# A CIN tower on one NeuronCore: VectorE's wide operations one step later, another order of the first banks, and 48 matmuls ahead of the first tile

## Chip, core and metric

The kernel runs on one core of one Trainium2 chip. The metric is the device time of one execution in microseconds; the median of three runs of the kernel before is 1737.9 us (1737.83 to 1738.03).

## What is computed

A recommendation tower: 32 embedding rows are gathered for each of 1024 samples, two CIN layers (outer products over the fields, contracted with a filter, ReLU, sums over the embedding's 32 columns) follow, and then three small dense layers.

```python
e = stack([tbl_f[ids[:, f]] for f in range(32)], axis=1)      # (1024, 32 fields, 32 dims)
x0 = prev = e
for W in (filter_0, filter_1):                                # (1, 1024, 128), (1, 4096, 128)
    z = einsum('bhd,bmd->bhmd', x0, prev)
    cur = relu(einsum('bpd,pn->bnd', z.reshape(b, h * m, d), W[0]))
    prev = cur; outs.append(cur)
z = sum(concatenate(outs, axis=1), axis=-1)                   # (1024, 256)
h = relu(concatenate([z, dense_ctx], axis=1) @ W_top1 + b_top1)
h = relu(h @ W_top2 + b_top2)
y = h @ W_top3
```

## The kernel before

**Tiles, slots, steps.** The batch is cut into 8 blocks of 128 samples. A tile is 4 of the 32 embedding columns of one block, so there are 64 tiles; each tile holds four slots `g` (one embedding column each). The second layer needs in every slot eight products of 128x128 by 128x512 (`product`), each made of three matmuls (lines 605, 606, 607), because the operands are split in a high and a low part. Four of the eight banks go to ScalarE (`for_act`, two PSUM banks in a ring) and four to VectorE (`for_dve`, three PSUM banks in a ring). A tile so has 16 **steps**, numbered 0 to 15: in step s TensorE makes one bank for ScalarE, which belongs to the slot two further on (`A_LEAD = 2`), and one for VectorE.

**ScalarE** scales each of its banks in four instructions (`scale_bank`, line 361) into `scaled`, and GpSimd adds the 16 scaled parts of a slot in three adds (`fold_products`, lines 267, 270, 275). **VectorE** takes its banks in four multiply-adds each (`multiply_add`, line 520); the first two of a slot start from GpSimd's `fold`, and the last slot's result is merged and summed (lines 526, 539). Here they are called the four adds of a bank.

**Wide operations.** Between these, VectorE prepares the first layer of tile t + 2: five products `z1` of x with its shifted replicas (`z1_chunk`, line 475), the low parts (`z1_low`, line 481, and `half_low`, line 487), and for tile t + 1 the low part of the first layer's result (`p_low`, line 492) and its sum (`sum1`, lines 501 and 504). Each stands behind the third add of the bank of the step that a table names, and the fourth add of that bank follows it. ScalarE has its own places (`place_r`, `z1_high`, `half_high`, `relu1`), each behind the four scalings of a step. TensorE's first-layer matmuls `l1` stand behind the second product of their step: `L1_AT = {9: 2, 11: 3, 13: 0, 15: 4}` and `L1_END = {1: 1}` for the tile before; chunk 4 is `half_hl` (line 589).

**Order and waits.** Every engine runs in the order in which its program is written. TensorE waits for ScalarE to have taken the bank two before (`a_taken`), for VectorE to have finished the bank three before (`mac`), and at step 8 for `p_low` of the next tile, because `for_act` is two slots ahead there:

```python
if n >= D_RING:
    pe.wait_ge(mac, H_BANK * (n - D_RING + 1))
```

**The start.** GpSimd gathers 32 rows of block 0 and `EARLY` = 22 of block 1 ahead of its first fold. VectorE turns x, SyncE stores it to DRAM (`store_x`) and reads it back six times per tile as replicas `x_rep`. ScalarE then places tile 0's x in PSUM (`place_r(0)`), the first layer of tile 0 runs, `relu1(0)` and `p_low(0)` follow, and TensorE's first products start. ScalarE's next instruction is `place_r(1)`, which waits for tile 1's replicas; the first `scale_bank` stands behind it. TensorE makes eight banks for ScalarE (slots 0 and 1) with tile 1's `l1` between, before its loop over slots starts.

Of the kernel before, what the change touches and what calls it, by code (L numbers as in the profile page):

```python
# [16 lines left out]
N1 = 128  # L17
# [11 lines left out]
A_BANKS = 4  # L29
D_BANKS = BANKS - A_BANKS  # L30
A_LEAD = 2
A_UNITS = A_BANKS * H_BANK
EARLY = 22
MACS = D_BANKS * H_BANK

S_CHUNK = P // FIELDS
# [4 lines left out]
SPLIT = 2  # L41
# [10 lines left out]
D_RING, D_AT = 3, 5  # L52
# [6 lines left out]
L1_AT = {9: 2, 11: 3, 13: 0, 15: 4}  # L59
L1_END = {1: 1}  # L60
L1_ORDER = (2, 3, 0, 4, 1)
P_AT, SUM1_AT = 4, 5
Z1_AT = {2: 0, 3: 2, 6: 3, 8: 4, 9: 1}
Z1_ORDER = (0, 2, 3, 4, 1)
LOW_AT = 14
HI_AT = {5: 0, 12: 1}
LOW_AFTER = {2: 0}
HALF_HIGH_AT, HALF_AT = 10, 12
R_AT, RELU_AT = 0, 3
TURN_AT = 10  # L70
SUM2_AT = 8


def build_dlrm(nc, ctx_t, ids, tables, w_top1, b_top1, w_top2, b_top2, w_top3, filt0, filt0_t, mask0, filt1, ident, out):
    es = ExitStack()
    with es:
# [18 lines left out]
        w0_hi = sb("w0_hi", [P, SPLIT, N1], F32R)  # L95
# [93 lines left out]
        STORES = 2  # L189
# [126 lines left out]
        def _(act):  # L316
# [9 lines left out]
            def place_r(t):  # L326
                wait_replica(act, t, 0)
                if t >= 1:
                    act.wait_ge(z1_ready, Z1_OPS * t)
                if t > SPLIT_FROM:  # L330
                    act.wait_ge(z1_lo_dve, t - SPLIT_FROM)
                nc.scalar.activation(ps[:, R_BANK, :], x_rep[:, t % 2, 0, :], ACT.Copy).then_inc(r_ready, 1)  # L332
# [22 lines left out]
            def scale_bank(g, c):  # L355
                n = A_BANKS * g + c
                act.wait_ge(ya_ready, n + 1)
                if c == 0 and g >= 3:
                    act.wait_ge(folded, g - 2)
                for j in range(H_BANK):  # L360
                    one = nc.scalar.activation(scaled[:, g % 3, H_BANK * c + j, :],  # L361
                                               ps[:, A_AT + n % A_RING, j * N2:(j + 1) * N2], ACT.Copy,
                                               scale=field_scalar(g, H_BANK * c + j))
                one.then_inc(a_taken, 1)
# [8 lines left out]
            place_r(0)  # L373
            half_high(0)
            relu1(0)
            place_r(1)
            for g in range(A_LEAD):
                for c in range(A_BANKS):
                    scale_bank(g, c)
                if g == 0:  # L380
                    half_high(1)
            place_r(2)
# [193 lines left out]
        def _(pe):  # L576
# [63 lines left out]
            def turn_sum2(k):  # L640
# [2 lines left out]
                pe.wait_ge(sum1_done, min(T_BLOCK * (k + 1) + 2, TILES))  # L643
                nc.tensor.transpose(s2_ps, sum2_rows[:, k % 2, :], eye[:]).then_inc(s2_turned, 1)

            pe.wait_ge(w0_lo_ready, 2)
            for n in L1_ORDER:
                l1(0, n)
            pe.wait_ge(w1_lo_ready, 1)
            between = dict(zip((2, 4, 5, 6), L1_AT.values()))  # L650
            for n in range(A_LEAD * A_BANKS):
                for_act(n // A_BANKS, n % A_BANKS)
                if n in between:
                    l1(1, between[n])
            for g in range(SLOTS):
                t, dd = g // D_TILE, g % D_TILE
                for c in range(A_BANKS):
                    step = A_BANKS * dd + c
                    if g + A_LEAD < SLOTS:
                        for_act(g + A_LEAD, c)  # L660
                    for_dve(g, c)
                    if step in L1_END and t + 1 < TILES:
                        l1(t + 1, L1_END[step])
                    if step == SUM2_AT and t % T_BLOCK == 0 and t:
                        turn_sum2(block_of(t) - 1)
                    if step in L1_AT and t + 2 < TILES:
                        l1(t + 2, L1_AT[step])
                    if g >= SLOTS - A_LEAD and c == 3:
                        t1(0, g - (SLOTS - A_LEAD))
# [73 lines left out]
```

## Time and profile before

| | before |
|---|---|
| median of three runs | 1737.9 us |
| the profiled execution, its own time | 1738.2 us |
| its span | 1736.4 us |
| TensorE matmul busy | 1671.1 us, 96% |
| VectorE busy | 1583.6 us, 91% |
| GpSimd busy | 1494.4 us, 86% |
| ScalarE busy | 1312.0 us, 76% |

The profile is one execution. Matmuls overlap in it (the next starts while the last one drains), so TensorE's pace is read from the distance between the starts of instructions, and not from their durations. "PEld" are TensorE's weight loads, which run one instruction ahead of the matmuls. A row of the timeline shows the idle time just ahead of an instruction, and what ended it, in brackets.

### The profile page before, as it was taken

How to read it: one execution, taken by the hardware profiler on the slowest of the kernel's cores; microseconds unless marked ns; L12 is line 12 of the kernel's file. 1: busy time of each engine (PE TensorE's matmuls, PEld its weight loads, DVE VectorE, ACT ScalarE, POOL GpSimd, SP SyncE). 2: the span in 40 equal slices, each digit the busy share in tenths (PEclk: the TensorE clock that was granted, in tenths of full speed). 3: DMA queues.
4: the chain of work that ended last, by engine and by line, in shares of the span. 5: the costliest groups of instructions: out<-in, count | busy, mean ns of one | idle time of the engine just before them, and what ended most of it. 6: DMA issues, size and time to landing. Idle time of an engine off the chain costs nothing.

```text
span 1736.4 us, 27883 instructions
## 1 busy us (share of the span) xinstructions
PE 1671.1 (96%) x6932; PEld 1294.7 (75%) x6932; DVE 1583.6 (91%) x5222; ACT 1312.0 (76%) x4440; POOL 1494.4 (86%) x1106
## 2 busy tenths in 40 slices
PE   0599999999999999999999999999999999999999
PEld 0377777777777777777777777777777777777784
DVE  0599999999999999999999999999999999999992
ACT  1478777877787877787787788788777778878872
POOL 7897899999999999999999999998999987777771
PEclk9999999999999999999999999999999999999999
DMA  4521221222122122122212212212221211221000
GB/s 113 170 82 41 82 82 54 71 79 74 55 82 81 41 85 82 56 69 82 73 53 82 79 46 82 82 56 65 85 74 51 82 59 61 79 80 57 20 1 1
DMA packets 84374, 119.52 MB, mean 69 GB/s; under 512 B 13201, under 2 KB 34321, under 8 KB 84082
## 3 DMA queue, kind: packets, MB, share of 16 engines
q1 hardware_dynamic: 75586, 112.73, 20.3%
q0 software_dynamic: 8192, 4.21, 1.6%
q8 instruction: 55, 0.90, 0.2%
q14 instruction: 109, 0.89, 0.2%
q10 hardware_dynamic: 432, 0.79, 0.1%
HBM read 109.29 MB, written 8.39 MB: 68 GB/s over the span
## 4 chain that ended last, share of the span: by engine, by line
PE 95%; POOL 2%; DMA 1%; issue 1%; DVE 1%; SPq 0%; ACT 0%; DVEq 0%
PE ps L605 27%; PE ps L607 27%; PE ps L606 27%; PE ps L598 6%; POOL emb L260 2%; PE ps L593 2%; PE ps L592 2%; PE ps L595 2%; PE ps L589 1%; PE ps L679 1%; DMA x_by_field<-x_t 1%; DVE acc L520 0%; PE ps L637 0%; PE ps L638 0%; DMA x_rep<-x_by_field 0%
## 5 line engine op out<-in xcount | busy, mean ns | idle before, releaser
L361 ACT ACTIVATE scaled<-ps,emb 128x128 f32<-128x128 f32 x4096 | 1174.6, 378 | 333.4 <-PE ps L607 327.5
L520 DVE SCALAR_TENSOR_TENSOR acc<-ps,emb,acc 128x128 f32<-128x128 f32 x3328 | 953.3, 342 | 47.3 <-PE ps L607 44.8
L605 PE MATMUL ps<-w_lo,p_hi 128*128 128x512 f32 x2048 | 860.7, 420 | 5.8 <-ACT scaled L361 3.5
L607 PE MATMUL ps<-w_hi,p_lo 128*128 128x512 f32 x2048 | 803.1, 392 | 0.0
L606 PE MATMUL ps<-w_hi,p_hi 128*128 128x512 f32 x2048 | 800.8, 391 | 0.0
L267 POOL TENSOR_TENSOR scaled<-scaled 128x1024 f32<-128x1024 f32 x256 | 616.2, 2407 | 115.1 <-ACT scaled L361 112.6
L605 PEld LDWEIGHTS ps<-w_lo,p_hi 128*128 128x128 f32 x2048 | 384.6, 188 | 137.2 <-issue 31.3
L606 PEld LDWEIGHTS ps<-w_hi,p_hi 128*128 128x128 f32 x2048 | 384.8, 188 | 107.6 <-issue 30.4
L607 PEld LDWEIGHTS ps<-w_hi,p_lo 128*128 128x128 f32 x2048 | 384.4, 188 | 85.7
L270 POOL TENSOR_TENSOR scaled<-scaled 128x512 f32<-128x512 f32 x256 | 349.8, 1366 | 20.1
L260 POOL DMA_INDIRECT emb<-table,ids_sb x256 | 249.0, 973 | 50.0 <-issue 21.1
L275 POOL TENSOR_TENSOR fold<-scaled 128x256 f32<-128x256 f32 x256 | 192.8, 753 | 20.1
L598 PE MATMUL ps<-z,w_in 128*128 128x512 f32 x264 | 136.3, 600 | 57.3 <-DVE z L475 57.3
L475 DVE TENSOR_TENSOR z<-ps,x_rep 128x512 f32<-128x512 f32 x258 | 175.2, 681 | 6.0 <-ACT ps L332 3.4
L520 DVE SCALAR_TENSOR_TENSOR acc<-ps,emb,fold 128x128 f32<-128x128 f32 x512 | 154.6, 344 | 18.7 <-PE ps L607 15.9
L598 PEld LDWEIGHTS ps<-z,w_in 128*128 128x128 f32 x264 | 50.3, 191 | 70.8 <-issue 58.3
L520 DVE SCALAR_TENSOR_TENSOR ps<-ps,emb,acc 128x128 f32<-128x128 f32 x256 | 89.8, 351 | 0.0
L280 POOL TENSOR_TENSOR z_lo<-z,z_hi 128x512 fp32r<-128x512 f32 x62 | 80.0, 1291 | 0.0
L487 DVE TENSOR_TENSOR half_hl<-z,half_hl 64x512 fp32r<-64x512 f32 x64 | 71.6, 1118 | 4.3 <-ACT half_hl L347 2.3
L526 DVE TENSOR_TENSOR ps<-ps,acc 128x128 f32<-128x128 f32 x256 | 74.2, 290 | 0.0
L539 DVE SCALAR_TENSOR_TENSOR sum_rows<-ps,sum_rows 128x128 f32<-128x128 f32 x248 | 69.6, 281 | 0.0
L332 ACT ACTIVATE ps<-x_rep 128x512 f32<-128x512 f32 x64 | 39.7, 620 | 35.0 <-DMA x_rep<-x_by_field 35.0
(55 smaller groups left out, 703.5 us busy)
## 6 DMA issues: line engine op xcount, KB each, us to landing
x_rep<-x_by_field SPq DMA_DIRECT2D x381, 256.0 KB, 3.8
x_by_field<-x_t SPq DMA_DIRECT2D x128, 64.0 KB
emb<-table,ids_sb POOLq DMA_INDIRECT x256, 2.4
scaled<-filt SPq DMA_DIRECT2D x1, 2048.0 KB, 13.0
t_w<-w_top SPq DMA_DIRECT2D x2, 512.0 KB, 11.0
x_rep<-x_by_field ACTq DMA_DIRECT2D x3, 256.0 KB, 5.8
w_in<-filt SPq DMA_DIRECT2D x1, 384.0 KB, 3.9
w_in<-filt_t SPq DMA_DIRECT2D x1, 384.0 KB, 4.0
```

The lines of the kernel that those rows point to most:

```text
L260: nc.gpsimd.indirect_dma_start(emb[:, k % 3, f, :], None, tables[f], bass.IndirectOffsetOnAxis(ids_sb[:, k, f:f + 1].bitcast(U32), 0)).the ...
L267: nc.gpsimd.tensor_tensor(scaled[:, s, 0:8, :], scaled[:, s, 0:8, :], scaled[:, s, 8:16, :], ALU.add).then_inc(halved, 1)
L270: nc.gpsimd.tensor_tensor(scaled[:, s, 0:4, :], scaled[:, s, 0:4, :], scaled[:, s, 4:8, :], ALU.add).then_inc(halved, 1)
L275: nc.gpsimd.tensor_tensor(fold[:, s, :, :], scaled[:, s, 0:2, :], scaled[:, s, 2:4, :], ALU.add).then_inc(folded, 1)
L280: nc.gpsimd.tensor_tensor(z1_lo[:, n, :], z1[:, n, :], z1_hi[:, n, :].bitcast(F32), ALU.subtract).then_inc(z1_lo_pool, 1)
L361: one = nc.scalar.activation(scaled[:, g % 3, H_BANK * c + j, :], ps[:, A_AT + n % A_RING, j * N2:(j + 1) * N2], ACT.Copy, scale=field_sca ...
L475: nc.vector.tensor_tensor(to, by_group(x_ps), by_group(x_rep[:, t % 2, 1 + n, :]), ALU.mult).then_inc(z1_ready, 1)
L520: nc.vector.scalar_tensor_tensor(to, ps[:, D_AT + n % D_RING, j * N2:(j + 1) * N2], field_scalar(g, H_BANK * (A_BANKS + c) + j), before, A ...
L598: last = nc.tensor.matmul(to, w0_in[:, 0, n, :], z1[:, n, :], start=first, stop=done)
L605: nc.tensor.matmul(to, p_hi[:, t % 2, cols], w1_lo[:, c, :], start=True, stop=False)
L606: nc.tensor.matmul(to, p_hi[:, t % 2, cols], w1_hi[:, c, :], start=False, stop=False)
L607: return nc.tensor.matmul(to, p_lo[:, t % 2, cols], w1_hi[:, c, :], start=False, stop=True)
```

## The change

Nine numbers of VectorE's and ScalarE's tables move up by one step: `p_low` from 4 to 5, `sum1` from 5 to 6, the `z1` chunks of steps 6, 8 and 9 to 7, 9 and 10, `z1_low` from 14 to 15, `half_low` from 12 to 13, the turn of x from 10 to 11; on ScalarE `z1_high` of chunk 1 from 12 to 13, `half_high` from 10 to 11, `place_r` from 0 to 1. TensorE's places stay.

At the start `place_r(1)` moves behind the first two `scale_bank`, TensorE makes VectorE's first three banks between ScalarE's second to fourth bank (`FIRST_D`), tile 1's `l1` chunks stand two, one, one and one banks later, GpSimd gathers two rows less ahead of its first fold, and 48 matmuls of 256 columns, whose result nobody reads, are put ahead of the first `l1`; they wait for the first stored x.

```diff
+FIRST_D = (1, 2, 3)
+WARM = 48
-EARLY = 22
+EARLY = 20
...
-P_AT, SUM1_AT = 4, 5
-Z1_AT = {2: 0, 3: 2, 6: 3, 8: 4, 9: 1}
+P_AT, SUM1_AT = 5, 6
+Z1_AT = {2: 0, 3: 2, 7: 3, 9: 4, 10: 1}
...
             relu1(0)
-            place_r(1)
             for g in range(A_LEAD):
                 for c in range(A_BANKS):
                     scale_bank(g, c)
+                    if g == 0 and c == 1:
+                        place_r(1)
...
             pe.wait_ge(w0_lo_ready, 2)
+            pe.wait_ge(x_stored, 16 * STORES)
+            for n in range(WARM):
+                nc.tensor.matmul(ps[:, D_AT, 0:SPLIT * N1], w0_hi[:, 0, :], w0_hi[:].rearrange("p c n -> p (c n)"),
+                                 start=True, stop=True)
             for n in L1_ORDER:
                 l1(0, n)
             pe.wait_ge(w1_lo_ready, 1)
-            between = dict(zip((2, 4, 5, 6), L1_AT.values()))
+            between = dict(zip((4, 5, 6, 7), L1_AT.values()))
             for n in range(A_LEAD * A_BANKS):
                 for_act(n // A_BANKS, n % A_BANKS)
+                if n in FIRST_D:
+                    for_dve(0, FIRST_D.index(n))
                 if n in between:
                     l1(1, between[n])
...
-                    for_dve(g, c)
+                    if g or c >= D_RING:
+                        for_dve(g, c)
```

VectorE's queue in the second tile of the loop, before, from the slot's first bank (step 4) on; L526 is the merge, L539 the slot's sum, L492 `p_low`, L504 `sum1`, L475 a `z1` chunk:

```order
L520 SCALAR_TENSOR_TENSOR acc<-ps,emb,fold 128x128 x2
L526 TENSOR_TENSOR ps<-ps,acc 128x128
L520 SCALAR_TENSOR_TENSOR acc<-ps,emb,acc 128x128
L492 SCALAR_TENSOR_TENSOR p_lo<-ps,p_hi 128x512
L520 SCALAR_TENSOR_TENSOR acc<-ps,emb,acc 128x128
L539 SCALAR_TENSOR_TENSOR sum2_rows<-ps,sum2_rows 128x128
L520 SCALAR_TENSOR_TENSOR acc<-ps,emb,acc 128x128 x3
L504 SCALAR_TENSOR_TENSOR sum1_wide<-ps,sum1_wide 128x512
L520 SCALAR_TENSOR_TENSOR acc<-ps,emb,acc 128x128 x4
L475 TENSOR_TENSOR z1<-ps,x_rep 128x4x4x32
L520 SCALAR_TENSOR_TENSOR acc<-ps,emb,acc 128x128 x4
```

The same place of the changed kernel, whose lines are numbered three higher:

```order
L523 SCALAR_TENSOR_TENSOR acc<-ps,emb,fold 128x128 x2
L529 TENSOR_TENSOR ps<-ps,acc 128x128
L523 SCALAR_TENSOR_TENSOR acc<-ps,emb,acc 128x128 x2
L542 SCALAR_TENSOR_TENSOR sum2_rows<-ps,sum2_rows 128x128
L523 SCALAR_TENSOR_TENSOR acc<-ps,emb,acc 128x128 x3
L495 SCALAR_TENSOR_TENSOR p_lo<-ps,p_hi 128x512
L523 SCALAR_TENSOR_TENSOR acc<-ps,emb,acc 128x128 x4
L507 SCALAR_TENSOR_TENSOR sum1_wide<-ps,sum1_wide 128x512
L523 SCALAR_TENSOR_TENSOR acc<-ps,emb,acc 128x128 x4
L478 TENSOR_TENSOR z1<-ps,x_rep 128x4x4x32
```

The slot's first bank now holds no wide operation, and `p_low`, `sum1` and the `z1` chunk each follow four adds later.

ScalarE's queue at the start, before, from tile 0's `place_r` on (L332 is `place_r`, L353 `relu1`):

```order
L332 ACTIVATE ps<-x_rep 128x512
L347 ACTIVATE half_hl<-z1 128x512
L353 ACTIVATE p_hi<-ps 128x512
L332 ACTIVATE ps<-x_rep 128x512
L361 ACTIVATE scaled<-ps,emb 128x128 x16
L347 ACTIVATE half_hl<-z1 128x512
```

And in the changed kernel (two lines further down):

```order
L334 ACTIVATE ps<-x_rep 128x512
L349 ACTIVATE half_hl<-z1 128x512
L355 ACTIVATE p_hi<-ps 128x512
L363 ACTIVATE scaled<-ps,emb 128x128 x8
L334 ACTIVATE ps<-x_rep 128x512
L363 ACTIVATE scaled<-ps,emb 128x128 x8
L349 ACTIVATE half_hl<-z1 128x512
```

Eight scalings, which are two banks, now stand ahead of the second `place_r`.

## Rows read from the trace of the kernel before

**Rows 1.** The page, chain of work that ended last, shares of the span by engine.

```profile
PE 95%; POOL 2%; DMA 1%; issue 1%; DVE 1%; SPq 0%; ACT 0%; DVEq 0%
```

**Rows 2.** Busy time by stretch: from:to, length; PE, PEld, DVE, ACT, POOL; clock, DMA.

```profile
64.40:80.20 15.80, 12.15 (x44) 8.12 (x45) 4.53 (x8) 11.95 (x43) 12.96 (x13) 1.00 0.57 174
80.20:103.40 23.20, 22.76 (x92) 16.78 (x91) 22.37 (x68) 17.55 (x62) 22.13 (x16) 1.00 0.44 138
131.00:335.00 204.00, 204.00 (x858) 160.10 (x857) 196.86 (x653) 162.01 (x554) 180.88 (x133) 1.00 0.22 70
```

**Rows 3.** Waits between 130 and 1560 us, 56 tiles: us in total, times, longest.

```profile
PEld ps L605 <- DVE acc L520: 16.2, 56, 0.4
```

**Rows 4.** Timeline of TensorE's matmuls around step 9 of one tile: start, duration.

```profile
525.51 0.39 PE L606 MATMUL ps<-w_hi,p_hi 128*128 128x512 f32 x1
525.74 0.39 PE L607 MATMUL ps<-w_hi,p_lo 128*128 128x512 f32 x1
526.00 0.50 PE L605 MATMUL ps<-w_lo,p_hi 128*128 128x512 f32 x1
526.34 0.40 PE L606 MATMUL ps<-w_hi,p_hi 128*128 128x512 f32 x1
```

**Rows 5.** Timeline of weight loads: step 9 with a transposed sum, and a step 15.

```profile
500.48 0.19 PEld L605 LDWEIGHTS ps<-w_lo,p_hi 128*128 128x128 f32 x1 [0.18 <-DVE acc L520]
...
511.79 0.19 PEld L589 LDWEIGHTS ps<-half_hl,w_lhh 128*128 128x128 f32 x1
```

**Rows 6.** Timeline of VectorE in the same tile, steps 2 to 7.

```profile
517.30 0.87 DVE L520 SCALAR_TENSOR_TENSOR acc<-ps,emb,acc 128x128 f32<-128x128 f32 x3 [0.64 <-PE ps L607]
...
520.58 0.60 DVE L520 SCALAR_TENSOR_TENSOR acc<-ps,emb,fold 128x128 f32<-128x128 f32 x2
...
522.60 0.86 DVE L520 SCALAR_TENSOR_TENSOR acc<-ps,emb,acc 128x128 f32<-128x128 f32 x3
523.38 0.68 DVE L504 SCALAR_TENSOR_TENSOR sum_wide<-ps,sum_wide 128x512 f32<-128x512 f32 x1
...
525.61 1.11 DVE L520 SCALAR_TENSOR_TENSOR acc<-ps,emb,acc 128x128 f32<-128x128 f32 x4
```

**Rows 7.** Timeline of all engines at the start, up to the third product.

```profile
49.91 2.16 ACTq L205 DMA_DIRECT2D x_rep<-x_by_field x3
...
57.26 4.67 PE L598 MATMUL ps<-z,w_in 128*128 128x512 f32 x6 [57.26 <-DVE z L475]
...
59.10 0.34 PEld L598 LDWEIGHTS ps<-z,w_in 128*128 128x128 f32 x1 [0.34 <-issue]
...
59.95 0.34 PEld L598 LDWEIGHTS ps<-z,w_in 128*128 128x128 f32 x1 [0.52 <-DVE z L475]
...
64.49 0.19 PEld L605 LDWEIGHTS ps<-w_lo,p_hi 128*128 128x128 f32 x1 [2.30 <-issue]
...
67.70 0.60 ACT L332 ACTIVATE ps<-x_rep 128x512 f32<-128x512 f32 x1 [4.05 <-DMA x_rep<-x_by_field]
...
68.24 3.32 ACT L361 ACTIVATE scaled<-ps,emb 128x128 f32<-128x128 f32 x12
...
69.41 0.50 PE L605 MATMUL ps<-w_lo,p_hi 128*128 128x512 f32 x1 [3.27 <-ACT scaled L361]
```

**Rows 8.** Stretch around the landing of the third tile's replicas, columns as in rows 2.

```profile
77.50:78.00 0.50, 0.50 (x3) 0.40 (x3) 0.00 (x0) 0.50 (x3) 0.42 (x2) 1.00 0.06 16
```

**Rows 9.** Timeline of all engines: first fold, first adds, step 2 of the loop.

```profile
75.29 2.42 POOL L267 TENSOR_TENSOR scaled<-scaled 128x1024 f32<-128x1024 f32 x1
...
80.01 0.61 DVE L520 SCALAR_TENSOR_TENSOR acc<-ps,emb,fold 128x128 f32<-128x128 f32 x2 [5.63 <-PE ps L607]
...
80.27 0.19 PEld L605 LDWEIGHTS ps<-w_lo,p_hi 128*128 128x128 f32 x1 [0.24 <-issue]
```

**Rows 10.** Timeline of all engines around `half_low` of the loop's first tile.

```profile
99.43 2.41 POOL L267 TENSOR_TENSOR scaled<-scaled 128x1024 f32<-128x1024 f32 x1
99.55 2.86 DVE L487 TENSOR_TENSOR half_hl<-z,half_hl 64x512 fp32r<-64x512 f32 x1
```

More of the change, by code:

```diff
@@ L61 @@
 L1_ORDER = (2, 3, 0, 4, 1)
-P_AT, SUM1_AT = 4, 5
-Z1_AT = {2: 0, 3: 2, 6: 3, 8: 4, 9: 1}
+P_AT, SUM1_AT = 5, 6
+Z1_AT = {2: 0, 3: 2, 7: 3, 9: 4, 10: 1}
 Z1_ORDER = (0, 2, 3, 4, 1)
-LOW_AT = 14
-HI_AT = {5: 0, 12: 1}
+LOW_AT = 15
+HI_AT = {5: 0, 13: 1}
 LOW_AFTER = {2: 0}
-HALF_HIGH_AT, HALF_AT = 10, 12
-R_AT, RELU_AT = 0, 3
-TURN_AT = 10
+HALF_HIGH_AT, HALF_AT = 11, 13
+R_AT, RELU_AT = 1, 3
+TURN_AT = 11
 SUM2_AT = 8
```

## The prediction, made before the changed kernel was run

> **What bounds the kernel now.** I read the chain of waits first. It is 95% TensorE, with 2% of GpSimd's gathers ahead of it [rows 1]: after the start-up the time is TensorE's work plus whatever makes it pause. The second view is busy time by stretch. In the steady part 858 matmul records fit in 204 us, 4.21 per us; in the first stretch, 64.4 to 80.2 us, only 44 fit in 15.8 us, which is 10.5 us of work at the steady pace, so 5.3 us are holes; in the next 23.2 us there are 92, worth 21.9 us, so another 1.3 us are lost [rows 2]. The third view is the waits of the steady part: TensorE's weight load waits for VectorE once in each tile, 56 times in 56 tiles, 16.2 us in total or 0.29 us each [rows 3]. Nothing else stops TensorE there. So there are two places where time can be had: one wait per tile, and the start.
>
> **What the wait per tile really costs.** The 0.29 us are the load's idle time. The matmuls' starts tell TensorE's own loss: the normal distance is 0.23 us (525.51 to 525.74), and at the wait two distances are 0.26 and 0.34 us [rows 4]. With the exact normal pace of about 0.227 that is 0.60 less 0.454, or 0.146 us; the load that waits normally runs one matmul ahead, and that hides the rest. I take 0.146, with 0.29 as the far end.
>
> **The tables moved by one step.** The wait is step 9's bank for VectorE, which needs the bank of step 6 finished. VectorE starts step 2 at 517.30, after 0.64 us of waiting for TensorE, so its timing is tied to TensorE's there. Then steps 2 to 6 each hold a wide operation. Single costs, start to start [rows 6]: three adds take 0.78 (522.60 to 523.38), so an add 0.26; a wide operation adds 0.60; the slot's first bank has merge and sum besides, 2.02 in all (520.58 to 522.60). The fourth add of step 6 starts at 525.61 and ends some 0.34 later, and TensorE's load comes at 526.00.
> With the change the slot's first bank has no wide operation: step 5 starts at 522.60 - 0.60 = 522.00, and so the fourth add of step 6 starts at 525.01 and ends near 525.35. The load of step 9 would come at 525.74 without a wait. 0.35 us are to spare and the wait goes.
> What is late next? **p_low** now starts at 522.00 + 0.78 = 522.78 and ends at 523.46. TensorE needs it for step 8's bank for ScalarE, whose load stands three products, nine matmuls of 0.227, ahead of 525.74, at 523.70. 0.24 us are to spare, the thinnest of the new margins; the load's lead gives about 0.1 more. Step 8's bank for VectorE (524.38) needs step 5, whose last add now ends at about 523.72: 0.66 to spare. The `z1` chunk of step 7 ends at 526.75 and its `l1` starts after 529; chunks 9 and 10 leave three and a half steps, some 5 us, to `half_high` and `z1_high`, which moved as far. `place_r` behind step 1 finds ScalarE idle: it waits for TensorE there anyhow. GpSimd loses nothing: it is busy 180.9 of 204 us [rows 2].
> **half_low** moves from 508.5 to about 509.7 (fourth add and sum 0.45, three adds 0.78), and TensorE wants its result at 511.79 [rows 5]. Undisturbed it ends at 510.4. It can be held: in the loop's first tile it took 2.86 us, from just after the start of GpSimd's 2.41 us add to after its end [rows 10]. It has 1.3 us for such a hold.
> One more point lowers the sum. Every eighth tile holds a transposed sum as extra work for TensorE; its wait is 0.18 instead of 0.30 [rows 5], so this work is now hidden in the wait and would come out: there I count 0.03 gained. Tiles with the full pattern: 53 of the 60 behind the transient. **53 x 0.146 + 7 x 0.03 = 7.9 us.** The ends are 0 (the next wait takes all) and 60 x 0.29 = 17.4.
>
> **The start, order of banks.** Before, ScalarE stands at `place_r(1)` until 67.70, when the replicas land, and the first two banks are scaled from 68.24 on; TensorE, which had its first product at 64.49, stops 3.27 us until 69.41 [rows 7]. The replicas' landing does not depend on anything that is changed. Now ScalarE scales the first bank when it is there, 1.1 us after its first load, 65.6, and the second until 67.7, just ahead of `place_r(1)`; TensorE fills the time with VectorE's first three banks, 0.68 each, which are work of the loop. From 68.3 the queues run on: the fourth scaled bank is done at 70.4, `half_high(1)` after the fourth `z1` chunk, near 71.4, and bank by bank of 1.05 TensorE reaches step 0 of the loop at 75.0 and step 1 at 76.2. Then ScalarE meets `place_r(2)`: tile 2's replicas still keep the DMA queues busy until about 77.5 [rows 8]. So the next scaled bank is done at 79.1, and TensorE's step 2 starts at 79.2 against 80.27 [rows 9], with one VectorE bank more behind it (0.68): 1.7 us ahead. A ring of two banks costs up to 0.4 again behind that. Left: 1.5.
> Two gathers less ahead of the first fold start it at 75.29 - 2.5 = 72.8; VectorE's first adds, which followed it at 80.01 [rows 9], start at 77.4, and so VectorE is 2.6 us ahead of its old schedule and TensorE needs none of the waits that cost 1.3 us in the loop's first tile. The two gathers are made between later folds, where GpSimd keeps pace (one slot takes it about 5.7 us with a gather, TensorE 6.4). I take 1.5 + 1.3, with some 0.2 of the second tile's, as **3.0 us**; the ends are 1.0 and 4.5.
>
> **The 48 matmuls.** They start when x is stored, at 49.9 [rows 7]. The profile prints full clock there, but two passes of 512 columns of tile 0's first layer were 0.85 apart (59.10 to 59.95), 0.425 per pass, against 0.227 later: the slower of the two levels, 1.2 GHz. [...] But ScalarE waits for the replicas until 67.7 in any case, and by the sum above it has its two banks scaled just then without this help: worth 0 to 0.3. [...] I count 0.
>
> **Sum.** 1738.2 (profiled) - 7.9 - 3.0 = 1727.3; the median lies 0.3 below the profiled execution: **1727.0 us**, 0.6% faster.
>
> **Rivals.**
> A, the forecast: 1722 to 1731. Chance 0.60.
> B, the next wait takes the tile's gain: p_low's 0.24 us margin is worked out from single costs of 0.01 us precision over ten instructions, and if it fails TensorE waits one step earlier instead. Then only the start is gained: 1738.2 - 3.0 - 0.3 = 1734.9. For it: one step moved later is all that p_low gets. Against it: VectorE restarts at step 2 right behind TensorE in each tile. 0.14, and I call it "same".
> C, more than counted: the whole 0.29 us per tile, 17.4 in total, with the start: 1717.5. Steady matmuls are 0.227 apart in some stretches and 0.231 in others, for which I see no cause, and this could move too. 0.12.
> D, the start gives nothing, because the 48 matmuls overrun or tile 2's replicas bind fully: 1738.2 - 7.9 - 0.3 = 1730.0. 0.08.
> E, slower: half_low meets GpSimd's 2.41 us add in the steady part as it did once [rows 10]. It then ends at 509.7 + 2.86 = 512.56 and TensorE's matmul of step 15 is 0.8 us late. It decides from a hold of 1.3 us on. In every second tile that is 0.4 per tile; 60 x (0.4 - 0.146) = +15 us, less 3 of the start: 1750. Against it: of GpSimd's adds only the longest can hold it so long, and it would have to have started less than 1.1 us before. 0.06. The Trainium skill ("SBUF — State Buffer", section "SBUF: two separate sides") says that VectorE operations with two SBUF inputs and GpSimd's operations share a pair of ports as an exclusive lock for the whole instruction; the trace agrees with its 2.86 us, and by that rule a later place of half_low is as good or as bad as GpSimd's phase at that moment, no better for lying further apart.
>
> **Numbers.** Faster by over 0.2% (below 1734.4; less can't be told from no change here): A, C, D, 0.80. Same: B, 0.14. Slower: E, 0.06. Range 1719 to 1735: it leaves out E and most of C's far end.
>
> **What would show it.** The tile's period (204 us hold 858 records, 107 per tile: 25.5 us) should be 0.13 to 0.15 shorter, by the distance between `half_hl` matmuls; the row of waits of TensorE's load for VectorE in the steady part should be gone or under 3 us; p_low should end ahead of step 8's first load by 0.2 us or more; `half_low` should stay under 2 us. At the start ScalarE's first scaling should stand ahead of 66 us and TensorE's step 2 near 79; if ScalarE's second place_r comes later than 67.8, the 48 matmuls overran. The prediction is wrong if a new wait of about 0.15 us per tile stands at step 8 or 15, or if the first tile of the loop still loses more than 1 us.

## The result, and the profile after

The changed kernel takes 1725.76 us (median of four runs, 1725.09 to 1725.99) against 1737.87 us: a ratio of 0.9931, 95% interval 0.9918 to 0.9944. The forecast was 1727.0 us. The profiled execution took 1725.09 us, its span is 1723.3 us, 13.1 us under that of before; 1.2 of these 13.1 us are gathers that ran faster, as shown below.

The page's busy times and chain of the changed kernel (lines of its code are numbered two or three higher):

```profile
PE 1668.6 (97%) x6980; PEld 1305.5 (76%) x6980; DVE 1575.1 (91%) x5222; ACT 1333.8 (77%) x4440; POOL 1490.0 (86%) x1106
PE 95%; POOL 4%; issue 1%; DVE 0%; DMA 0%; ACT 0%; POOLq 0%; DVEq 0%
```

The chain is still TensorE, as in [rows 1]. GpSimd's share has grown from 2% to 4%: its last gathers and the first fold now stand in the chain, which becomes important below.

Busy time by stretch, the same lengths as in [rows 2], the first two begun at the first product (columns: from:to, length, then busy us and instructions of PE, PEld, DVE, ACT, POOL, clock, DMA share, GB/s):

```profile
61.90:77.70 15.80, 14.13 (x50) 9.08 (x51) 5.68 (x13) 12.07 (x42) 13.24 (x13) 1.00 0.59 183
77.70:100.90 23.20, 23.04 (x96) 17.54 (x95) 22.30 (x74) 18.92 (x65) 21.93 (x17) 1.00 0.46 146
131.00:335.00 204.00, 204.00 (x863) 161.54 (x862) 196.92 (x657) 165.85 (x558) 184.13 (x136) 1.00 0.23 70
```

50 matmuls instead of 44 fit in the first 15.8 us, 96 instead of 92 in the next 23.2, 863 instead of 858 in 204 us. Both places of the forecast are there.

The waits between 130 and 1560 us, an excerpt, columns as in [rows 3]:

```profile
ACT scaled L363 <- PE ps L610: 263.0, 674, 1.1
DVE acc L523 <- PE ps L610: 49.1, 62, 0.9
PEld ps L608 <- issue: 26.8, 112, 0.2
```

TensorE's wait for VectorE, 16.2 us in [rows 3], is gone from this view altogether. ScalarE and VectorE wait for TensorE, and no row has TensorE waiting for another engine; its short idle times marked "issue" stood in the trace of before too, with the same 26.8 us.

TensorE's matmuls at step 9, the place of [rows 4] (start, duration):

```profile
518.90 0.39 PE L610 MATMUL ps<-w_hi,p_lo 128*128 128x512 f32 x1
519.13 0.39 PE L608 MATMUL ps<-w_lo,p_hi 128*128 128x512 f32 x1
519.36 0.39 PE L609 MATMUL ps<-w_hi,p_hi 128*128 128x512 f32 x1
```

0.23 us from start to start through the bank at 519.13, which is VectorE's bank of step 9; before there stood 0.26 and 0.34. The distance between two `half_hl` matmuls, called the period below, is 25.37 us in 53 of the 60 tiles behind the transient, against a median of 25.52 before, and 25.49 to 25.55 in the seven with a transposed sum. Over these 60 tiles it adds up to 1522.98 us instead of 1531.20: 8.2 us.

VectorE in the same tile, steps 2 to 7, with the weight load of `half_hl` that the times are counted from ahead of it, in a second fence:

```profile
510.47 0.87 DVE L523 SCALAR_TENSOR_TENSOR acc<-ps,emb,acc 128x128 f32<-128x128 f32 x3 [0.32 <-PE ps L610]
...
515.95 0.68 DVE L495 SCALAR_TENSOR_TENSOR p_lo<-ps,p_hi 128x512 fp32r<-128x512 f32 x1
516.55 1.11 DVE L523 SCALAR_TENSOR_TENSOR acc<-ps,emb,acc 128x128 f32<-128x128 f32 x4
517.58 0.68 DVE L507 SCALAR_TENSOR_TENSOR sum_wide<-ps,sum_wide 128x512 f32<-128x512 f32 x1
518.18 1.12 DVE L523 SCALAR_TENSOR_TENSOR acc<-ps,emb,acc 128x128 f32<-128x128 f32 x4
```

```profile
504.96 0.19 PEld L592 LDWEIGHTS ps<-half_hl,w_lhh 128*128 128x128 f32 x1
...
516.87 0.19 PEld L608 LDWEIGHTS ps<-w_lo,p_hi 128*128 128x128 f32 x1
```

`p_low` starts 515.95 - 504.96 = 10.99 us behind the load of `half_hl`; the prediction's 522.78 less 511.79 is 10.99 too. It ends at 516.63, and TensorE's load of step 8 stands at 516.87: 0.24 to spare, as worked out. The last add of step 6 starts at 518.18 and lasts 0.34, and step 9's load comes one matmul ahead of 519.13, near 518.90: it finds the bank free.

The start (timeline of all engines, excerpt):

```profile
48.69 2.16 ACTq L207 DMA_DIRECT2D x_rep<-x_by_field  x3
48.80 7.45 PE L653 MATMUL ps<-w_hi 128*128 128x256 f32 x48 [48.80 <-DMA x_by_field<-x_t]
62.99 2.18 ACT L363 ACTIVATE scaled<-ps,emb 128x128 f32<-128x128 f32 x8 [1.84 <-PE ps L610]
66.05 0.60 ACT L334 ACTIVATE ps<-x_rep 128x512 f32<-128x512 f32 x1 [0.88 <-DMA x_rep<-x_by_field]
71.69 2.40 POOL L269 TENSOR_TENSOR scaled<-scaled 128x1024 f32<-128x1024 f32 x1
75.49 0.60 ACT L334 ACTIVATE ps<-x_rep 128x512 f32<-128x512 f32 x1 [0.87 <-DMA x_rep<-x_by_field]
76.36 0.61 DVE L523 SCALAR_TENSOR_TENSOR acc<-ps,emb,fold 128x128 f32<-128x128 f32 x2 [5.80 <-POOL fold L277]
77.21 0.19 PEld L608 LDWEIGHTS ps<-w_lo,p_hi 128*128 128x128 f32 x1 [1.54 <-ACT scaled L363]
```

This execution has its x stored at 48.69 and not at 49.91: its gathers ran 1.2 us faster. The change does not touch this; the traces of the experiments have it between 48.5 and 49.7, and e1, which has the old start, at 48.76. So the start is compared from that row on. The first product comes 13.30 us behind it (14.58 before), step 2 of the loop 28.52 (30.36), VectorE's first add 27.67 (30.10), and the fourth `half_hl`, where the steady part begins, 75.51 (79.16): 3.65 us. With the 8.2 us of the tiles that is 11.9 of the measured 12.1 us; between the two traces, 1.2 + 3.65 + 8.2 is the whole 13.1.

### The profile page after: what moved, and what is told of

Its sections match the earlier page's. It is cut to its first block, busy times and chain, and to the rows that moved or that the text cites. A ratio compares the mean times of both kernels' runs of the same rounds, so it can differ in the third digit from the quotient of the medians.

```text
span 1723.3 us, 27980 instructions
## 1 busy us (share of the span) xinstructions
PE 1668.6 (97%) x6980; PEld 1305.5 (76%) x6980; DVE 1575.1 (91%) x5222; ACT 1333.8 (77%) x4440; POOL 1490.0 (86%) x1106
## 4 chain that ended last, share of the span: by engine, by line
PE 95%; POOL 4%; issue 1%; DVE 0%; DMA 0%; ACT 0%; POOLq 0%; DVEq 0%
PE ps L610 27%; PE ps L608 27%; PE ps L609 27%; PE ps L601 6%; POOL emb L262 3%; PE ps L596 2%; PE ps L595 2%; PE ps L598 2%; PE ps L592 1%; PE ps L690 1%; PE ps L640 0%; PE ps L641 0%; POOL scaled L269 0%; DVE acc L523 0%; PE ps L697 0%
## 5 line engine op out<-in xcount | busy, mean ns | idle before, releaser
L523 DVE SCALAR_TENSOR_TENSOR acc<-ps,emb,acc 128x128 f32<-128x128 f32 x3328 | 940.4, 340 | 55.7 <-PE ps L610 53.4
L272 POOL TENSOR_TENSOR scaled<-scaled 128x512 f32<-128x512 f32 x256 | 335.1, 1309 | 20.1
L277 POOL TENSOR_TENSOR fold<-scaled 128x256 f32<-128x256 f32 x256 | 203.3, 794 | 20.1
L490 DVE TENSOR_TENSOR half_hl<-z,half_hl 64x512 fp32r<-64x512 f32 x64 | 64.9, 1014 | 2.1
```

Source lines behind the costliest of these rows:

```text
L272: nc.gpsimd.tensor_tensor(scaled[:, s, 0:4, :], scaled[:, s, 0:4, :], scaled[:, s, 4:8, :], ALU.add).then_inc(halved, 1)
L277: nc.gpsimd.tensor_tensor(fold[:, s, :, :], scaled[:, s, 0:2, :], scaled[:, s, 2:4, :], ALU.add).then_inc(folded, 1)
L523: nc.vector.scalar_tensor_tensor(to, ps[:, D_AT + n % D_RING, j * N2:(j + 1) * N2], field_scalar(g, H_BANK * (A_BANKS + c) + j), before, A ...
```

## The experiments

The times of whole runs of one kernel lie up to 1.9 us apart. Part of this is the gathers, and part is TensorE's granted clock at the start (1.00 is 2.4 GHz, 0.50 is 1.2 GHz), of which more below. So each experiment is also read by three numbers of its trace: the tile's period, "start", the time from stored x (the first DMA row of ScalarE) to the fourth `half_hl`, and where needed a single wait. The start is from one execution each. It moves with the landing of the third tile's replicas, which in the new order came 26.2 to 27.7 us behind the stored x without any edit that should change it, so differences under about 0.5 us in that column tell nothing. The ratios are against executions of the kernel before that were taken alongside (medians 1738.08 to 1738.55), not against 1737.87. All diffs are against the changed kernel unless it says otherwise.

| | median us | ratio, 95% interval | period | start |
|---|---|---|---|---|
| before | 1737.87 | | 25.52 | 79.16 |
| changed | 1725.76 | 0.9931, 0.9918 to 0.9944 | 25.37 | 75.51 |
| e1 tables only | 1728.91 | 0.9948, 0.9934 to 0.9962 | 25.37 | 78.89 |
| e2 start only | 1734.86 | 0.9980, 0.9971 to 0.9989 | 25.52 | 76.66 |
| e5 one chunk | 1727.04 | 0.9933, 0.9919 to 0.9946 | 25.37 | 77.21 |
| e6 p_low later | 1775.82 (one run) | | 26.12 | 78.00 |
| e3 no 48 matmuls | 1725.93 | 0.9928, 0.9915 to 0.9942 | 25.37 | 75.64 |
| e4 22 rows early | 1728.55 | 0.9946, 0.9930 to 0.9961 | 25.37 | 78.02 |
| e11 no first banks | 1726.20 | 0.9934, 0.9919 to 0.9949 | 25.37 | 75.93 |
| e12 x ahead | 1728.69 | 0.9948, 0.9933 to 0.9963 | 25.37 | 78.13 |
| e9 third x later | 1725.76 | 0.9930, 0.9916 to 0.9943 | 25.37 | 75.80 |
| e7 half_low, one input | 1725.33 | 0.9929, 0.9914 to 0.9944 | 25.37 | 75.78 |
| e8 ScalarE busy | 1726.82 | 0.9935, 0.9920 to 0.9950 | 25.37 | 78.15 |
| e10 chunk at step 0 | 1724.53 | 0.9925, 0.9911 to 0.9938 | 25.35 | 75.46 |

**e1 and e2: each half of the change alone.** e1 is the kernel before with the new tables (`P_AT` to `TURN_AT`), e2 the changed kernel with the old ones.

> Theory: the two halves of the change are independent; the tables alone take away one wait of 0.15 us in each of 53 tiles (tile 25.37 instead of 25.52 us between half_hl matmuls) and little in the 7 tiles with a transposed sum, 8.2 us as the traces of before and after show it. So about 1729.7 us (ratio 0.9953), first product at the place it had before. Rival: the tile's gain is had only together with the new start (VectorE ahead from the first tile on): then the period is 25.52 and the time 1737.5.

> The start of the changed kernel with the old tables. Theory: 12.1 - 8.2 = 3.9 us gained, so about 1734.0 us (0.9978), the tile at 25.52 us with TensorE's one wait of 0.30 us per tile at step 9. Rival: the start's lead is given back in the first tiles, because VectorE's clustered wide operations make TensorE wait there again (it lost 1.3 us in the first tile before): then 1735.3.

The tables alone bring the period to 25.37 and the 60 tiles to 1522.98 us; the start alone leaves both where they were (25.52, TensorE's load waits 16.2 us for VectorE in the steady part again). The steady gain is the tables' in full. At the start e2 lies between its theory and its rival: of 3.65 us the new order gives 2.50 alone. In the loop's first tile of e2 two of TensorE's loads wait for VectorE again (timeline of weight loads, and below it VectorE's `half_low`):

```profile
88.59 0.19 PEld L608 LDWEIGHTS ps<-w_lo,p_hi 128*128 128x128 f32 x1 [0.41 <-DVE acc L523]
...
99.86 0.19 PEld L608 LDWEIGHTS ps<-w_lo,p_hi 128*128 128x128 f32 x1 [0.69 <-DVE acc L523]
```

```profile
96.58 2.84 DVE L490 TENSOR_TENSOR half_hl<-z,half_hl 64x512 fp32r<-64x512 f32 x1
```

The larger of the two waits is not the work of clustered wide operations: `half_low`, at its old place, took 2.84 us behind a GpSimd add, as the 2.86 of [rows 10], and VectorE's adds came late behind it. The matmuls lose 0.25 us there. Another 0.4 us of the shortfall is the third tile's replicas, which in this trace landed 0.4 us later behind the stored x than in that of the changed kernel.

The tables alone show 0.27 us of the start, but that trace holds something that the one of before does not. TensorE's load waited 4.1 us for ScalarE to take its first bank, and from 69.1 us on its granted clock was half for 3.4 us (busy time by stretch, clock third from the end; first e1, then e12, which comes below):

```profile
69.20:72.50 3.30, 3.30 (x8) 2.22 (x7) 0.78 (x2) 1.77 (x8) 2.39 (x4) 0.50 0.90 296
68.50:71.20 2.70, 2.68 (x6) 2.15 (x7) 2.02 (x4) 1.99 (x8) 2.09 (x3) 0.50 0.54 167
```

That 0.9 us of the 3.65 were had by both halves together only is therefore not shown. Executions of like clock say otherwise. Of the 15 executions of the kernel before beside e1 and e2, four had a mean clock of 1.000 (median 1737.6 us) and eleven of 0.998 or 0.999 (median 1738.9). All five of e1 were below 1.000 and are 10.0 us under the eleven; all eleven of e2 were at 1.000 and are 2.7 us under the four. Together that is 12.7 us, no less than the whole gain.

These clocks show something that the sum of the prediction did not have. With `place_r(1)` ahead of ScalarE's first bank (before, e1, e12), only 8 of 42 executions taken in the experiments kept a mean clock of 1.000. With it behind two banks, the changed kernel's four among them, 50 of 52 did. In the traces of the old order TensorE's load of the third product waits 3.7 to 4.1 us; in those of the new order no load behind the first layer waits over 2.3 us. A long stop does not settle it by itself: in the profiled execution of before the wait was 3.7 us and the clock stayed at 1.00. Where the clock fell, the kernel before was about 1.3 us slower (1738.9 against 1737.6).

**e5: one number of eleven.** (The change moves eleven table entries, eight of VectorE's and three of ScalarE's, not nine as the text ahead of the prediction counts.)

```diff
-P_AT, SUM1_AT = 5, 6
-Z1_AT = {2: 0, 3: 2, 7: 3, 9: 4, 10: 1}
+P_AT, SUM1_AT = 4, 5
+Z1_AT = {2: 0, 3: 2, 7: 3, 8: 4, 9: 1}
...
```

(with `LOW_AT`, `HI_AT`, `HALF_HIGH_AT`, `HALF_AT`, `R_AT` and `TURN_AT` as before too)

> The new start, the old tables, and one single number moved: the z1 chunk of step 6 goes to step 7. Theory: TensorE's wait hangs on the end of step 6's bank alone, so one wide operation (0.60 us) out of steps 2 to 6 gives all of the tile's gain: tile 25.37 us, time 1725.8 as the changed kernel, the wait for VectorE gone. Rival: spacing as such matters, and with p_low and sum1 still at 4 and 5 and chunks at 8 and 9 part of the wait stays: over 25.42 us per tile, 1729 or more.

The period is 25.37: one wide operation out of the five banks ahead of the wait gives all of the steady gain. Spacing as such is worth nothing there. In the first tile the other numbers are worth something: the start is 77.21 instead of 75.51, with loads waiting 0.99, 0.61 and 0.94 us for VectorE (timeline of weight loads, then VectorE's `half_low`):

```profile
85.80 0.19 PEld L608 LDWEIGHTS ps<-w_lo,p_hi 128*128 128x128 f32 x1 [0.99 <-DVE acc L523]
87.63 0.19 PEld L608 LDWEIGHTS ps<-w_lo,p_hi 128*128 128x128 f32 x1 [0.61 <-DVE acc L523]
100.53 0.19 PEld L608 LDWEIGHTS ps<-w_lo,p_hi 128*128 128x128 f32 x1 [0.94 <-DVE acc L523]
```

```profile
97.20 2.90 DVE L490 TENSOR_TENSOR half_hl<-z,half_hl 64x512 fp32r<-64x512 f32 x1
```

The matmuls stand 0.56, 0.17 and 0.51 us at these places. The last one is `half_low` at its old place again, 2.90 us long behind GpSimd's add. The first two are VectorE still catching up, and in this trace it began 0.7 us later behind the stored x (first add at 28.37 against 27.67). The trace is of the slowest of the five executions. So the expected 1725.8 was missed at the start, by 1.2 us in the median and 1.7 in the trace, and not in the tile.

**e6: the thinnest margin, crossed.**

```diff
-P_AT, SUM1_AT = 5, 6
-Z1_AT = {2: 0, 3: 2, 7: 3, 9: 4, 10: 1}
+P_AT, SUM1_AT = 6, 7
+Z1_AT = {2: 0, 3: 2, 8: 3, 9: 4, 10: 1}
```

> The changed kernel with p_low, sum1 and the z1 chunk of step 7 one more step later (6, 7, 8). It measures the margin of p_low. In the changed kernel p_low starts 10.99 us behind half_hl and ends at 11.67, and TensorE's load of step 8 stands at 11.91. One step later without a wide operation in step 5 moves it by four adds, 1.03 us, to an end of 12.70, so the load is 0.84 us late; the matmuls lose about 0.12 to 0.15 less, 0.70 us per tile: 61 x 0.70 = 43, about 1768 us, tile 26.07, the wait named p_low at step 8. Rival: VectorE's schedule gives with TensorE and the p_low wait is under 0.3 per tile, below 1744.

The waits of the steady part, and one of them in the timeline of weight loads:

```profile
PEld ps L608 <- DVE p_lo L495: 48.7, 55, 1.0
```

```profile
532.41 0.19 PEld L608 LDWEIGHTS ps<-w_lo,p_hi 128*128 128x128 f32 x1 [0.89 <-DVE p_lo L495]
```

The period is 26.12, 0.05 from the expected 26.07. The load waits 0.89 us and the matmuls lose 0.75. This is rival B of the prediction made real: one step more and the gain of 12 us is a loss of 38. The whole time was 8 us over the expected one. The full tiles explain 3 of it (0.05 each), the tiles with a transposed sum, which took 26.51 and more, another 2, and a start of 78.0 instead of 75.5 another 2.5.

**e3: the 48 matmuls.**

```diff
-            for n in range(WARM):
-                nc.tensor.matmul(ps[:, D_AT, 0:SPLIT * N1], w0_hi[:, 0, :], w0_hi[:].rearrange("p c n -> p (c n)"),
-                                 start=True, stop=True)
```

> The changed kernel without the 48 matmuls ahead of the first layer. Theory: tile 0's first layer is at the low clock again, the first product comes 1.3 us later, but ScalarE waits 0.88 us for tile 1's replicas behind its two banks, so only 0.4 us of the 1.3 reach the time: 1726.2 us. Rival one: the whole 1.3 us is lost, 1727.1. Rival two: nothing, 1725.8.

Timeline of weight loads and ScalarE at the first layer without them:

```profile
59.05 0.34 PEld L601 LDWEIGHTS ps<-z,w_in 128*128 128x128 f32 x1 [0.52 <-DVE z L478]
59.91 0.34 PEld L601 LDWEIGHTS ps<-z,w_in 128*128 128x128 f32 x1 [0.52 <-issue]
...
64.69 2.18 ACT L363 ACTIVATE scaled<-ps,emb 128x128 f32<-128x128 f32 x8 [1.84 <-PE ps L610]
66.71 0.66 ACT L334 ACTIVATE ps<-x_rep 128x512 f32<-128x512 f32 x1
```

The first layer is at 1.2 GHz again (0.86 for two passes, against 0.43 in the changed kernel) and the first product 1.0 us later. But ScalarE's `place_r(1)` now follows its two banks without a wait, and at 66.71 it stands 17.34 us behind the stored x, as with the 48 (17.36). Start 75.64 against 75.51: 0.13 us, so that rival two is right. The 48 matmuls do what they are for, and it is worth nothing measurable, because the replicas bind. How much they bring the first product forward is less sure than this pair says: without them it came 13.9 (e1), 14.3 (e3) and 14.6 us (before) behind the stored x, with them 13.2 to 13.9.

**e4, e11, e12: the parts of the new start, taken back one at a time.**

```diff
-EARLY = 20
+EARLY = 22
```

> The changed kernel with 22 rows of block 1 gathered ahead of GpSimd's first fold instead of 20. VectorE's first add then comes 2.5 us later (27.7 to 30.2 us behind the stored x). Theory: VectorE's lead is what spares TensorE its waits in the loop's first tile, so up to 1.3 us come back: 1726.3 to 1727.0 us. Rival: the lead is in TensorE's banks alone, and the time stays at 1725.8.

```diff
-FIRST_D = (1, 2, 3)
+FIRST_D = ()
...
-                    if g or c >= D_RING:
-                        for_dve(g, c)
+                    for_dve(g, c)
```

> The changed kernel, but VectorE's first three banks are back in the loop. They are 2.0 us of TensorE's work that now fill its waits for ScalarE. Theory: in the loop TensorE still waits for ScalarE there (1.54 and 0.50 us in the changed kernel), so the banks fill these waits instead and about 0.6 us of the 2.0 are lost: 1726.4. Rivals: all 2.0 (1727.8) or nothing.

```diff
             relu1(0)
+            place_r(1)
...
-                    if g == 0 and c == 1:
-                        place_r(1)
```

> The changed kernel with tile 1's x ahead of ScalarE's first bank again. Theory: ScalarE's two banks, 2.1 us, then stand behind the replicas' landing, and this is the larger part of the start's gain: 1.5 to 2.1 us lost, 1727.3 to 1727.9. Rival: the third tile's replicas, which land 9 us later, absorb it: under 0.5 us lost.

The two gathers cost 2.51 us of start, not the 1.3 at most that were expected: all of the 2.5 us that they take. The timeline of e4 shows how:

```profile
75.00 2.38 POOL L269 TENSOR_TENSOR scaled<-scaled 128x1024 f32<-128x1024 f32 x1
79.64 0.61 DVE L523 SCALAR_TENSOR_TENSOR acc<-ps,emb,fold 128x128 f32<-128x128 f32 x2 [8.62 <-POOL fold L277]
80.82 0.19 PEld L608 LDWEIGHTS ps<-w_lo,p_hi 128*128 128x128 f32 x1 [0.86 <-DVE acc L523]
...
88.71 0.19 PEld L608 LDWEIGHTS ps<-w_lo,p_hi 128*128 128x128 f32 x1 [1.04 <-DVE p_lo L495]
```

TensorE has its banks early, and then waits for VectorE, which waits for GpSimd's fold. The place of `place_r(1)` costs 2.62 us (e12), more than the 1.5 to 2.1 expected. There the first banks are scaled late, and then ScalarE waits for TensorE (ScalarE's rows):

```profile
66.81 0.60 ACT L334 ACTIVATE ps<-x_rep 128x512 f32<-128x512 f32 x1 [4.70 <-DMA x_rep<-x_by_field]
70.20 1.14 ACT L363 ACTIVATE scaled<-ps,emb 128x128 f32<-128x128 f32 x4 [0.71 <-PE ps L609]
72.22 1.14 ACT L363 ACTIVATE scaled<-ps,emb 128x128 f32<-128x128 f32 x4 [0.88 <-PE ps L609]
```

These two waits stand where TensorE's clock is half (the second row of the stretches under e2): the matmuls from 68.5 to 71.2 are 0.43 us apart instead of 0.23, some 1.2 us in all. So a part of the 2.62 us is the clock's and not the order's. All four executions of e12 had a mean clock below 1.000, and how large this part is stays open.

The costs do not add. The four parts taken back one at a time (e3, e4, e11, e12) cost 0.13 + 2.51 + 0.42 + 2.62 = 5.7 us; all taken back together, with the new tables kept, which is e1, cost 3.38 us (78.89 against 75.51; e1 also takes back the places of tile 1's `l1` chunks, which no run does alone). That is less than their sum and more than the largest. Two chains lead to the same point, one by ScalarE's banks and one by GpSimd's fold. They are not separate either: in e12 GpSimd's first fold itself waits 0.96 us for ScalarE and begins 24.0 us behind the stored x instead of 23.0. VectorE's three banks made ahead are worth nothing that could be shown (e11): 0.42 us, in a trace whose third replicas landed 0.5 us later; TensorE makes these banks in the loop's waits instead.

**e9: the same step once more.** `place_r(2)` behind two banks of slot 2 instead of ahead of them.

```diff
-            place_r(2)
             for g in range(SLOTS):
...
                         scale_bank(g + A_LEAD, c)
+                    if step == R_AT and t == 0:
+                        place_r(2)
```

> The changed kernel with tile 2's x placed behind the first two banks of slot 2, as tile 1's already is behind two of slot 0. In the changed kernel ScalarE waits 0.87 us for these replicas and TensorE's load waits 1.54 us for the bank behind it. Theory: both banks come some 1.4 us earlier and TensorE is 0.9 to 1.4 us ahead at the loop's first half_hl: about 1724.6 us. Rival: VectorE's z1 chunk of step 2 then waits for place_r, or GpSimd's fold is the next wait, and nothing is gained: 1725.8.

Nothing is gained (start 75.80). The 1.54 us wait for ScalarE's bank goes, but TensorE then waits 1.0 us for `p_low` and 0.7 for VectorE's add in the first tile, where the changed kernel has one wait of 0.51 for `p_low`. VectorE's chain, which hangs on GpSimd's fold, is as late as TensorE's, which was the rival of its expectation; that agrees with e4.

**e7: the hold of half_low.** The low part is made by scaling `z1` by a constant, with one SBUF input; the subtraction of the high part is left out.

```diff
-                nc.vector.tensor_tensor(half_hl[64:P, :], z1[64:P, SHIFTS, :], half_hl[64:P, :].bitcast(F32),
-                                        ALU.subtract).then_inc(half_lo, 1)
+                nc.vector.tensor_scalar(half_hl[64:P, :], z1[64:P, SHIFTS, :], 0.001, None,
+                                        ALU.mult).then_inc(half_lo, 1)
```

> The changed kernel with half_low as an operation with one SBUF input (a scaling of z1 by a constant; the subtraction of the high part is left out). It tells whether its long durations (mean 1.01 us, up to 2.9) are a hold by GpSimd's adds, and whether they cost anything. Theory: every half_low takes 0.6 to 0.7 us, GpSimd's second add never takes more than 1.31, and the time stays at 1725.8 (within 0.5) because the hold ends before TensorE's step 15. Rival: the hold costs time in some tiles, then up to 3 us less.

`half_low` in the changed kernel, by groups of instructions (busy us, mean ns of one, idle before):

```profile
L490 DVE TENSOR_TENSOR half_hl<-z,half_hl 64x512 fp32r<-64x512 f32 x64 | 64.9, 1014 | 2.1
```

and in e7:

```profile
L490 DVE TENSOR_SCALAR half_hl<-z 64x512 fp32r<-64x512 f32 x64 | 45.6, 713 | 2.1
```

The mean falls from 1014 to 713 ns, but not because the hold is gone. In the changed kernel `half_low` takes 0.69 us undisturbed; in 50 of the 64 tiles it takes longer, and each time it ends 0.55 to 0.56 us behind the end of the GpSimd add that was running when it started. In e7 it takes 0.42 undisturbed; in 53 tiles it takes longer, up to 1.41, and ends 0.28 to 0.30 behind that add. So the form with one input is held as often as the other and is only shorter by itself. GpSimd's second add still took up to 1.48 us, against the 1.31 expected. These parts of the expectation failed, and the run does not tell what the time would be without a hold. That the hold costs nothing in the steady part is read elsewhere: no wait of TensorE for `half_low` stands in the changed kernel's waits, and with a result 0.27 us earlier in e7 the period is the same 25.37.

**e8: what sets TensorE's pace.** In all traces VectorE's and ScalarE's banks follow each other at 0.680 us on TensorE between steps 4 and 9 and at 0.693 elsewhere. ScalarE works there without a wait, so it was given more work elsewhere: in-place copies of 128x512, five per tile.

```diff
+                    if step in (0, 2, 10, 12, 14):
+                        if spun[0]:
+                            act.wait_ge(spin, spun[0])
+                        nc.scalar.activation(w0_in[:, 1, 0:4, :], w0_in[:, 1, 0:4, :], ACT.Copy).then_inc(spin, 1)
+                        spun[0] += 1
```

> The changed kernel with five extra copies of 128x512 per tile on ScalarE (steps 0, 2, 10, 12, 14), 0.5 us each, on data nobody reads later. TensorE's banks follow each other at 0.680 us while ScalarE works without waiting for it (steps 4 to 9) and at 0.693 elsewhere. If ScalarE's waiting is what makes the pace differ, the extra work brings the 0.680 to the other steps: 20 banks x 0.013 = 0.2 to 0.3 us per tile, period 25.15, about 1712 us. If it is not, the period stays at 25.37 or grows where a copy holds up a bank; 1725.8 or more.

ScalarE's waits for TensorE fall from 263 to 159 us and the period stays at 25.37, bank by bank with the same distances to 0.001 us. The idea falls. (The start is 2.6 us longer in this trace. The copies stand in ScalarE's way there, the third replicas landed 0.9 us later, and from 80.3 us on the clock was half for 3.4 us; the three executions with a mean clock of 1.000 took 1726.15 to 1726.96 us, the traced one 1727.61.) It shows something else: 2.6 us more of ScalarE's work per tile costs the steady part nothing.

**e10: the place in TensorE's own stream.**

```diff
-L1_END = {1: 1}
+L1_END = {0: 1}
-LOW_AT = 15
-HI_AT = {5: 0, 13: 1}
+LOW_AT = 14
+HI_AT = {5: 0, 12: 1}
```

> The changed kernel with the last first-layer chunk of a tile one step earlier on TensorE (step 0 instead of 1; its inputs z1_low and z1_high a step earlier too). TensorE's banks follow each other at 0.680 us only from the fifth bank behind that chunk on, until the next chunk at step 9, whatever ScalarE and VectorE do. Theory: the slower 0.694 hangs on the place behind a chunk in TensorE's own stream, so the fast stretch begins two banks sooner: tile 25.34 instead of 25.37 us, 1.7 us less, 1724.1. Rival: it hangs on the step or the time in the tile, and nothing moves; 1725.8.

Weight loads of each bank's first matmul behind the chunk (L595 to L598), in the changed kernel:

```profile
508.42 0.19 PEld L598 LDWEIGHTS ps<-z_lo,w_hi 128*128 128x128 f32 x1
508.65 0.19 PEld L608 LDWEIGHTS ps<-w_lo,p_hi 128*128 128x128 f32 x1
...
511.43 0.19 PEld L608 LDWEIGHTS ps<-w_lo,p_hi 128*128 128x128 f32 x1
...
512.11 0.19 PEld L608 LDWEIGHTS ps<-w_lo,p_hi 128*128 128x128 f32 x1
```

and in e10:

```profile
507.72 0.19 PEld L598 LDWEIGHTS ps<-z_lo,w_hi 128*128 128x128 f32 x1
507.96 0.19 PEld L608 LDWEIGHTS ps<-w_lo,p_hi 128*128 128x128 f32 x1
...
510.73 0.19 PEld L608 LDWEIGHTS ps<-w_lo,p_hi 128*128 128x128 f32 x1
...
511.41 0.19 PEld L608 LDWEIGHTS ps<-w_lo,p_hi 128*128 128x128 f32 x1
```

In both, the four banks behind the chunk take 2.77 to 2.78 us, 0.694 each, and from the fifth on a bank takes 0.68. The chunk stands one step earlier, and the fast stretch now has thirteen bank distances at 0.680 where it had eleven. The 60 tiles take 1521.78 instead of 1522.98 us. That is 1.2 of the expected 1.7 us, and at 1724.53 us (0.9925) it is the fastest kernel here, by the traces rather than by the intervals, which overlap. Why the banks behind a chunk are 2% slower stays open.

## Why the prediction was right

**The wait per tile** (forecast 7.9 us, measured 8.2). The step that could have gone wrong was its price. The waits' own row gives 0.29 us per tile, 17.4 in all; the distance of matmul starts gave 0.146, and 0.15 is what came. The transposed sums came out of hiding as worked out: 25.49 to 25.55 against 25.52. Rival C, which took the whole 0.29, is refuted.

**Where VectorE would be.** The single costs (0.26, 0.60, 2.02) placed `p_low` to 0.01 us, and e6 confirmed the margin behind it to 0.05 us. Rival B is refuted with the margin it turned on.

**Edits costed at nothing** (chunks 9 and 10, `z1_high`, `half_high`, `place_r`): e5 shows it from the other side: with ten of the eleven numbers back at their places, these five among them, the period is the same.

**half_low** stayed at or under 1.79 us, and no tile waited for it. Rival E did not come about. It was set out as if the 2.41 us add had held `half_low` once. In the trace of before it did so in 32 of the 64 tiles, with durations up to 1.85 us in the steady part; at its place one step later this add holds it in two tiles, and the shorter adds behind it do in the others. The Trainium skill ("SBUF — State Buffer", section "SBUF: two separate sides") says that a VectorE operation with two SBUF inputs and a GpSimd operation that reads SBUF take a pair of ports as an exclusive lock, the one that starts first for its whole length; the 50 tiles in which `half_low` ended 0.55 to 0.56 us behind a GpSimd add agree. For the one-input form of e7 the same section names VectorE's modes that use both ports; the 53 held tiles agree with that too, though no run here tells which mode it was in. The old place was not harmless at the start: holds of 2.84 to 2.90 us cost the matmuls 0.25 us in e2, 0.27 in the kernel before and 0.51 in e5, while at the new place the hold in the same tile was 1.67 us in the changed kernel and no load waited behind it.

**The start** (forecast 3.0, measured 3.65) was near in its sum and wrong in its make-up, so that its closeness is in part luck. The replicas of the third tile let ScalarE go at 26.80 us behind the stored x and not at 27.6, which makes step 2 of the loop 1.8 us early instead of 1.1. And the step "VectorE is 2.6 us ahead of its old schedule and TensorE needs none of the waits that cost 1.3 us" treated the gathers as worth at most 1.3 us beside the banks' 1.5. e4 and e12 show chains that meet instead: without the two gathers' 2.5 us, 2.51 are lost, without the banks' order 2.62, the latter with a fall of the clock in it, and without either (e1) 3.38. The terms of this start are neither a sum nor simply the smaller of two. The sum also has no term for the clock, whose mean was below 1.000 in most executions of the old order and in few of the new one. The two profiled executions both kept it, so their 3.65 us hold none of this.

**The 48 matmuls** ended 7.45 us after they began, ahead of the first layer. ScalarE's second `place_r` came at 66.05 and not behind 67.8, so they did not overrun. They were worth 0.13 us in e3, which one trace does not tell from nothing; the forecast counted 0 and allowed 0.3. The first product came 1.3 us sooner than in the trace of before and 1.0 sooner than in e3. Rival D is refuted.

**The total** is 1.2 us under the forecast of 1727.0. The tiles gave 0.3 more than counted and the start 0.65 more; the rest is within what executions of one kernel differ by.

## What to carry to other kernels

Read what a wait costs the bound engine from the distance of its instructions' starts; the idle time of a weight load that runs ahead counted it twice here. When an engine's queue is tied to the bound engine at one point, a handful of start-to-start costs from there place every later operation to hundredths of a microsecond: find the one operation in front of the wait and move that, and work out which margin is crossed next, since one step further turned 12 us gained into 38 lost. At a start, look for every chain that arrives at the same point before pricing one, and read the granted clock of every trace that is compared: here the order that left TensorE waiting for some 4 us had a mean clock below 1.000 in most executions, two of its three traces show half clock for 3.4 us right behind that wait, and one experiment's cost was in part this.

## What was not expected of the hardware

TensorE's banks of three matmuls of 512 columns take 0.694 us on average in the four banks behind a group of other matmuls (the first layer's, which write another PSUM bank) and 0.680 from the fifth on, in every tile and every kernel here, whatever ScalarE does; moving the group moves the stretch (e10). The price is 2% of a bank, 0.2 to 0.3 us of each tile. The cause is open.

A load that waits for a semaphore and starts at the same moment as its matmul (0.26 and 0.34 us to the next two starts instead of 0.227 each) costs the matmuls less than its own idle time: half of it here, and in e6, where the wait was longer, 0.75 of 0.89 us.

`half_low` with one SBUF input was held by GpSimd's adds in as many tiles as with two (53 and 50 of 64), and its end followed the end of the add by a fixed time in every one: 0.28 to 0.30 us, and 0.55 to 0.56 us.
